# Six of 48 row pairs of the hidden state kept in SBUF and projected first, and the zero lanes of a copy written part by part

### What does this kernel compute?

```
def step(carry, xr):
    h, c = carry
    inp = jnp.concatenate([xr, h], axis=1)
    gates = lax.conv_general_dilated(inp, w_mid, (1,), 'SAME', ...) + b[None, :, None]
    i, f, g, o = jnp.split(gates, 4, axis=1)
    c2 = sigmoid(f) * c + sigmoid(i) * tanh(g)
    h2 = sigmoid(o) * tanh(c2)
    return ((h2, c2), h2)
...
y = jnp.einsum('oc,bchw->bohw', w_proj, feats)     # feats: forward and backward h
yn = (y - mu) * rsqrt(var + EPS)                   # statistics over all images and pixels
return relu(gamma * yn + beta) + x
```

### What was edited?

Two edits that do not touch each other's data.

1. *Pairs kept.* `KEPT = 3`. A tensor `shared` of 9216 floats per lane is allocated ahead of everything. h of pairs 0 to 2 and 45 to 47 is stored to it (`h_kept`) and no longer to `h_rows`; since the two scans meet every pair at both ends of the loop, SP's loop over the steps has its first three and its last rounds written out. `wp` is loaded after SP's first round of the recurrence. The projection takes the six kept pairs first, from `h_kept` and without a load, then pairs 3 to 44 through the four buffers; its first three turns of four pairs are written out on SP, PE, ACT and DVE. The arithmetic is the same, and each row lands in y and in the statistics where it did before.
2. *Zero lanes.* POOL's two DMAs of 24 x 2 rows of 48 KB at the start are gone. After each of the 48 copies of 48 lanes stands a DMA of 2 rows of 48 KB of zeros, for the same part and half.

So that `shared` fits, buffers of later blocks are cut from it: `x_in`, `wt`, `spare`, `h1p`, `h1d`, one of the four `acc`, and `zeros`. Their sizes and use are as before, their addresses are not.

```
+KEPT = 3
+KEPT_PX = 2 * B * W
+SHARED = 2 * KEPT * KEPT_PX
...
-                    sp.dma_start(h_rows[two, own, e if d == 0 else 1 - e], h_new[e][own]).then_inc(h_stored[e], 16)
+                    row = e if d == 0 else 1 - e
+                    if isinstance(two, int) and not KEPT <= two < H // 2 - KEPT:
+                        to = h_kept[own, two if two < KEPT else two - H // 2 + 2 * KEPT, row]
+                    else:
+                        to = h_rows[two, own, row]
+                    sp.dma_start(to, h_new[e][own]).then_inc(h_stored[e], 16)
...
             body(0, first=True)
-            with sp.Fori(1, STEPS // 2 - 2) as i:
+            sp.dma_start(wp[:], w_proj).then_inc(wp_loaded, 16)
+            for i in range(1, KEPT + 1):
+                body(i)
+            with sp.Fori(KEPT + 1, STEPS // 2 - KEPT) as i:
+                body(i)
+            for i in range(STEPS // 2 - KEPT, STEPS // 2 - 2):
                 body(i)
...
-            zeros = bass.AP(tensor=none.tensor, offset=none.offset, ap=[[0, X_PARTS], [0, 2], [1, 16 * B * W]])
-            for half in range(2):
-                gap = x_parts[:, HI * half + C:HI * half + HI].rearrange("n (s l) x -> n s (l x)", s=2)
-                pool.dma_start(gap, zeros).then_inc(x_copied, 16)
+            zeros = bass.AP(tensor=none.tensor, offset=none.offset, ap=[[0, 2], [1, 16 * B * W]])
             for i in range(X_PARTS):
                 pool.wait_ge(h_ready, 8 * i + 1)
                 at = i % HB * PX + i // HB * X1_PART
                 for half in range(2):
                     pool.dma_start(x_parts[i, HI * half:HI * half + C],
                                    x_lanes[half, :, at:at + X1_PART]).then_inc(x_copied, 16)
+                    gap = x_parts[i, HI * half + C:HI * half + HI].rearrange("(s l) x -> s (l x)", s=2)
+                    pool.dma_start(gap, zeros).then_inc(x_copied, 16)
...
+        def pair_at(i, n):
+            if isinstance(i, int) and BUFS * i + n < HERE:
+                place = BUFS * i + n
+                return place if place < KEPT else place - HERE + H // 2
+            return i * BUFS + (n - KEPT)
...
+        def loads_before(i, n):
+            return i - sum(1 for j in range(SHORT) if BUFS * j + n < HERE)
...
+                    if isinstance(i, int) and BUFS * i + n < HERE:
+                        continue
+                    if not isinstance(i, int) or loads_before(i, n):
+                        sp.wait_ge(row_summed, TURN * (i - 1) + ROWS * (n + 1))
+                    sp.dma_start(h_in[n][:], h_rows[pair_at(i, n)]).then_inc(h_loaded[n], 16)
...
+                    if isinstance(i, int) and BUFS * i + n < HERE:
+                        h = h_kept[:, BUFS * i + n]
+                    else:
+                        h = h_in[n]
+                        if k % ROWS == 0:
+                            pe.wait_ge(h_loaded[n], 16 * (loads_before(i, n) + 1))
...
-        x_in = [sb(f"x_in{n}", [P, PART]) for n in range(BUFS)]
+        x_in = [carved(shared, n * PART, PART) for n in range(BUFS)]
...
-            sp.wait_ge(x_copied, 16 * (2 * PARTS + 2))
+            sp.wait_ge(x_copied, 16 * 4 * PARTS)
...
+        wt = carved(shared, 0, WCOLS)
+        H1 = (CH + 2) * WP
+        h1 = [carved(shared, WCOLS + H1 * n, CH + 2, WP) for n in range(4)]
+        h1p, h1d = h1[0:2], h1[2:4]
+        acc = [sb(f"acc{n}", [P, CPX]) for n in range(3)] + [carved(shared, WCOLS + 4 * H1, CPX)]
```

More of the change, by code:

```diff
@@ L76, with carved @@
 WCOLS = W_ZT + 1
+def carved(shared, at, *shape):
+    size = 1
+    for n in shape:
+        size *= n
+    flat = shared[:, at:at + size]
+    if len(shape) == 1:
+        return flat
+    if len(shape) == 2:
+        return flat.rearrange("p (a b) -> p a b", a=shape[0])
+    return flat.rearrange("p (n a b c) -> p n a b c", n=shape[0], a=shape[1], b=shape[2])
 def at_least(eng, sem, value):
@@ L82, in at_least, with recurrence @@
         eng.wait_ge(sem, value)
-def recurrence(nc, x_steps, w_gates, w_kinds, h_rows, x_lanes, x_parts, x_copied):
+def recurrence(nc, x_steps, w_gates, w_kinds, h_rows, x_lanes, x_parts, x_copied, h_kept, w_proj, wp, wp_loaded):
     STEPS = H
@@ L453, in _, with projection @@
                                    x_lanes[half, :, at:at + X1_PART]).then_inc(x_copied, 16)
-def projection(nc, h_rows, w_proj, y, stats):
+                    gap = x_parts[i, HI * half + C:HI * half + HI].rearrange("(s l) x -> s (l x)", s=2)
+                    pool.dma_start(gap, zeros).then_inc(x_copied, 16)
+def projection(nc, h_rows, h_kept, wp, wp_loaded, y, stats):
     ROWS, BUFS = 2, 4
     TURN = ROWS * BUFS
+    TURNS = H // TURN
+    HERE = 2 * KEPT
+    SHORT = -(-HERE // BUFS)
     with ExitStack() as ctx:
@@ L470, in projection, with row_at, turns @@
         block = ctx.enter_context(nc.Block())
+        def pair_at(i, n):
[3 more added lines that the diff above has]
+            return i * BUFS + (n - KEPT)
+        def row_at(i, k):
+            return pair_at(i, k // ROWS) * ROWS + k % ROWS
+        def loads_before(i, n):
+            return i - sum(1 for j in range(SHORT) if BUFS * j + n < HERE)
+        def turns(eng, body):
+            for i in range(SHORT + 1):
+                body(i)
+            with eng.Fori(SHORT + 1, TURNS) as i:
+                body(i)
         @block.sync
         def _(sp):
-            sp.dma_start(wp[:], w_proj).then_inc(wp_loaded, 16)
             def body(i):
                 for n in range(BUFS):
[L478 to L485, removed]
+                    if isinstance(i, int) and BUFS * i + n < HERE:
[3 more added lines that the diff above has]
+                    sp.dma_start(h_in[n][:], h_rows[pair_at(i, n)]).then_inc(h_loaded[n], 16)
+            turns(sp, body)
         @block.tensor
@@ L489, in _, with body @@
             pe.wait_ge(wp_loaded, 16)
-            def body(i, first):
+            def body(i):
                 for k in range(TURN):
-                    if k % ROWS == 0:
-                        pe.wait_ge(h_loaded[k // ROWS], 16 * i + 16)
+                    n = k // ROWS
+                    if isinstance(i, int) and BUFS * i + n < HERE:
[4 more added lines that the diff above has]
+                            pe.wait_ge(h_loaded[n], 16 * (loads_before(i, n) + 1))
                     at_least(pe, row_kept, TURN * (i - 1) + k + 1)
@@ L809, in marks_pe, with gather @@
         return 2 + B
-def gather(nc, cst, par, w1, place, folded, wt, packs, packs_stored, passes):
+def gather(nc, shared, cst, par, w1, place, folded, packs, packs_stored, passes):
     ORDER = [pair + HB * half for pair in range(HB) for half in range(2)]
@@ L830, in gather @@
         half_of = sb("half_of", [P, 2])
-        spare = sb("spare", [P, WCOLS])
+        wt, spare = (carved(shared, n * WCOLS, WCOLS) for n in range(2))
         ps_w = [ctx.enter_context(nc.psum_tensor(f"ps_w{n}", [P, 512], F32)) for n in range(2)]
@@ L997, in _, with bottleneck @@
                 program(1)
-def bottleneck(nc, y, out_lanes, wt, packs, passes, mask_rows, masks_stored):
+def bottleneck(nc, shared, y, out_lanes, packs, passes, mask_rows, masks_stored):
     NP, ND, NZ = len(P_IMAGES), len(D_UNITS), len(GROUPS)
@@ L1021, in bottleneck @@
         z = [sb(f"z{n}", [P, CPX]) for n in range(2)]
-        zeros = sb("zeros", [P, W])
+        zeros = carved(shared, WCOLS + 4 * H1 + CPX, W)
         ps1 = ctx.enter_context(nc.psum_tensor("ps1", [P, 4, 512], F32))
@@ L1450, in sb @@
             return ctx.enter_context(nc.sbuf_tensor(name, shape, dt))
-        x_copied = ctx.enter_context(nc.semaphore("x_copied"))
-        recurrence(nc, x_steps, w_gates, w_kinds, h_rows, x_lanes, x_parts, x_copied)
+        x_copied, wp_loaded = (ctx.enter_context(nc.semaphore(name)) for name in ("x_copied", "wp_loaded"))
+        shared = sb("shared", [P, SHARED])
+        wp = sb("wp", [P, 64])
+        h_kept = carved(shared, 0, 2 * KEPT, 2, B, W)
+        recurrence(nc, x_steps, w_gates, w_kinds, h_rows, x_lanes, x_parts, x_copied, h_kept, w_proj, wp, wp_loaded)
         sums = sb("sums", [P, HB])
@@ L1459, in build @@
         y = sb("y", [P, HB, H, W])
-        wt = sb("wt", [P, WCOLS])
         with ExitStack() as own:
             stats = own.enter_context(nc.sbuf_tensor("stats", [P, 6 * H], F32))
-            projection(nc, h_rows, w_proj, y, stats)
+            projection(nc, h_rows, h_kept, wp, wp_loaded, y, stats)
             cst = own.enter_context(nc.sbuf_tensor("cst", [P, CONSTS], F32))
@@ L1474, in prefetch @@
                     sp.dma_start(to[:], src).then_inc(loaded, 16)
-            residual(nc, y, stats, consts, norms, x_parts, x_copied, sums, folded, prefetch, w_mask, b_mask, mask_rows,
+            residual(nc, shared, y, stats, consts, norms, x_parts, x_copied, sums, folded, prefetch, w_mask, b_mask, mask_rows,
                      masks_stored)
             selection(nc, sums, folded, cst, ws, bs, par, loaded, place, passes)
```

(4 more changed lines are left out.)

25 lines of the change are left out of this document (10 added, 15 removed).

### Where does the old version spend its time?

One profiled execution on the slowest core, in us unless ns is written; L12 is line 12 of the kernel. 1 busy time (PEld: TensorE's weight loads), 2 busy tenths in 40 slices (PEclk: granted clock), 3 DMA queues, 4 the chain that ended last, 5 costly groups with the idle time before them and its releaser, 6 DMA issues. The chain is left out here.

```text
span 1778.2 us, 43899 instructions
## 1 busy us (share of the span) xinstructions
PE 1623.9 (91%) x16562; PEld 1218.2 (69%) x16562; DVE 1385.7 (78%) x2200; ACT 1273.6 (72%) x2343; POOL 80.3 (5%) x138
## 2 busy tenths in 40 slices
PE   2999999999999999999999676468999999999996
PEld 2999999999999999999999522134333333333332
DVE  2777777777777777777777455865999999999996
ACT  1888888888888888888888544804666666666663
POOL 2000000000000000000000000000000000000000
PEclk9999999999999999999999899657999999999998
DMA  6566656565666666565666598910333333333333
GB/s 198 133 176 162 166 158 165 156 167 156 167 174 165 163 161 165 158 166 156 166 172 169 185 381 332 406 40 25 76 74 77 74 75 75 75 73 77 75 76 70
DMA packets 96779, 261.55 MB, mean 147 GB/s; under 512 B 21960, under 2 KB 27996, under 8 KB 96604
## 3 DMA queue, kind: packets, MB, share of 16 engines
q1 hardware_dynamic: 86680, 224.58, 42.4%
q0 software_dynamic: 9376, 35.40, 9.7%
q10 hardware_dynamic: 644, 0.49, 0.1%
HBM read 131.75 MB, written 89.80 MB: 125 GB/s over the span
## 5 line engine op out<-in xcount | busy, mean ns | idle before, releaser
L266 PE MATMUL gates<-state,w_high 64*128 64x384 f32 x4608 | 504.9, 337 | 0.0
L1382 DVE SCALAR_TENSOR_TENSOR acc<-h1d,wt,acc 128x768 f32<-128x768 f32 x480 | 483.3, 1017 | 25.9 <-ACT acc L1293 12.7
L266 PEld LDWEIGHTS gates<-state,w_high 64*128 64x128 f32 x4608 | 417.1, 185 | 0.0
L1160 PE MATMUL psd<-h1p,wt 64*64 64x384 f32 x3456 | 300.9, 487 | 11.3 <-ACT h2p L1325 11.3
L266 PE MATMUL gates<-x_both,w_high 64*128 64x384 f32 x2304 | 237.5, 338 | 35.3 <-DVE w_low L382 35.3
L266 PE MATMUL gates<-state,w_low 64*128 64x384 f32 x2304 | 267.8, 337 | 0.0
L1160 PEld LDWEIGHTS psd<-h1p,wt 64*64 64x64 f32 x3456 | 126.1, 132 | 186.7 <-issue 172.6
L266 PEld LDWEIGHTS gates<-x_both,w_high 64*128 64x128 f32 x2304 | 207.6, 186 | 35.2 <-issue 35.2
L319 ACT ACTIVATE sig_f<-gates 48x384 f32<-48x384 f32 x384 | 187.0, 487 | 37.7 <-PE gates L266 32.9
L266 PEld LDWEIGHTS gates<-state,w_low 64*128 64x128 f32 x2304 | 208.8, 185 | 0.0
L413 DVE TENSOR_TENSOR h_new<-sig_o,tanh_c 128x384 f32<-128x384 f32 x192 | 107.2, 559 | 122.2 <-ACT tanh_c L337 122.2
(11 more groups left out here) (138 smaller groups left out, 1549.1 us busy)
## 6 DMA issues: line engine op xcount, KB each, us to landing
x_taps<-x_both SPq DMA_DIRECT2D x192, 195.5 KB, 3.1
x_raw<-x_steps SPq DMA_DIRECT2D x192, 192.0 KB, 3.2
h_rows<-h_new SPq DMA_DIRECT2D x192, 192.0 KB, 2.7
h_in<-h_rows SPq DMA_DIRECT2D x48, 768.0 KB, 6.2
x_last<-x_both SPq DMA_DIRECT2D x192, 98.0 KB, 2.9
x_in<-x_parts SPq DMA_DIRECT2D x24, 768.0 KB, 8.6
out<-y SPq DMA_DIRECT2D x48, 336.0 KB, 5.3
out<-z POOLq DMA_DIRECT2D x48, 336.0 KB, 5.7
```

Of the source, the lines that this page charges most:

```text
L266: return nc.tensor.matmul(gates[p][d][:, m, 0:NH], w[own, n, m, :], moving[own], start=start, stop=stop)
L1160: mm = nc.tensor.matmul(psd[64 * m:64 * m + 64, i, 0:NH], wt[own, to:to + 64], h1[own, dy + 4 * m:dy + 4 * m + 4, dx:dx + W], start=(tap = ...
L1382: nc.vector.scalar_tensor_tensor(a, window(h1d[d % 2], tap), par(D_UNITS[s], TAP + tap), a, ALU.mult, ALU.add).then_inc(acc_done if tap == ...
```

### What were the times without the change?

| | us |
|---|---|
| median of 3 runs | 1782.24 |
| lowest, highest | 1781.21, 1783.23 |
| the profiled execution, its own time | 1780.0 |
| its span | 1778.2 |

### Did it help?

Faster: a run takes 1.3% less time than it did.

| | before | after |
|---|---|---|
| median, us | 1781.72 | 1759.23 |
| lowest, highest | 1780.24, 1783.23 | 1756.39, 1761.66 |
| runs | 4 | 4 |
| the profiled execution, its span | 1778.2 | 1757.4 |

The ratio of after to before is 0.9873, with a 95% interval of 0.9856 to 0.989. The change makes the kernel 22.5 us faster; 26.6 were forecast, and 1759.2 lies inside the range of 1751 to 1763. One run of experiment 2 took 2081.45 us at a mean granted clock of 0.74, where all other runs here have 0.94 to 0.97; it is left out of that experiment's ratio.

A forecast was written before the change was run, and what follows sets the result against it. PE bounds the recurrence, PE and DVE the bottleneck, loads the projection; the start waits for kinds. 1780.0 - 16.0 (start) - 10.6 (kept pairs) = 1753.4, plus 2.24 for the median: 1755.6 us, range 1751 to 1763.

The forecast's parts named there:

- Start: Before the first step: without the zero writes, kinds lands by 16.3 and PE starts at 19.2, not 35.27; gain 16 us.
- the bound of 16.3: At the start: largest gain in us, if kinds lands in the fastest 2.3 us and PE starts at 19.0.
- Rival A: At the start: something else holds kinds back, leaving the projection's gain and perhaps some of the start; 1769 us, chance 0.05.
- The zero writes in their new place: In the recurrence: 48 DMAs of 96 KB on POOL cost nothing, as x_raw has 5 us of cover.
- two signs for the zero writes: In the recurrence: longer than 966 us would blame the new zero writes; no new DVE wait for x_raw or sig_o was expected.
- the mild form of rival C: In the recurrence: one row too many on an engine, 0.3 us stall per part, 7 us; 1763 us, chance 0.06.
- The full form: In the recurrence: four rows hold one engine 8 us, 3 us stall at each of 24 parts; 1828 us, chance 0.03.
- The kept pairs: In the projection: six pairs without loads, 1.3 us lost to PE's low clock, then 37 loads at 2.02; gain 10.6 us.
- Rival B: In the projection: PE starts its written-out code late or at the low clock, gaining only 5 us; 1761 us, chance 0.09.
- The moved buffers: In later blocks: new addresses cost nothing; 10 ns per DVE tap either way would be 4.8 us.
- The sum: Whole kernel: 1780.0 - 16.0 - 10.6 = 1753.4 us, forecast as 1755.6 since the median lies 2.24 above the profiled execution.
- the forecast's own case: Whole kernel: the forecast with its own bounds, 1751 to 1760 us, chance 0.75.

The follow-up runs named there:

- experiment 2: Only the kept pairs, with the zeros in two large DMAs at the start as in the kernel before: 1766.3 us, ratio to before 0.9921.
- experiment 7: The changed kernel with all zeros in the two large DMAs of before, issued when the first h is ready: 1764.01 us, ratio to before 0.9911.
- experiment 3: The kernel before with only the zeros written part by part, in 2 rows of 48 KB: 1772.06 us, ratio to before 0.9958.
- experiment 4: The changed kernel with every zero write issued twice, the second into a tensor that nothing reads: 1876.64 us, ratio to before 1.0539.
- experiments 1 and 5: The changed kernel with each zero write in 16 rows of 6 KB (first: 1750.56 us) or in 4 rows of 24 KB (second: 1748.21 us).
- experiment 8: The changed kernel with zero writes in 16 rows and four kept pairs instead of six: 1753.24 us, ratio to before 0.9847.
- experiment 6: The changed kernel with zero writes in 16 rows, plus 72 unread PE products after the recurrence: 1751.55 us, ratio to before 0.9845.

### Why was the prediction right, and where not?

**Start: right.** The last of kinds was to land at 16.3, PE to begin at 19.2; it was 16.0 and 18.79. The gain was 16.48, just above the bound of 16.3. x_last came in time, with PE's group for it 2.70 us after the first, as before. Experiment 2 brings the wait back with the writes, and experiment 7 moves it with them. Rival A is out.

**The zero writes in their new place: the step that failed.** The prediction took nothing for them because x_raw had 5 us of cover. It did not look at x_last, the transfer with the least. In the trace of before:

```profile
514.51 1.24 SPq L201 DMA_DIRECT2D x_last<-x_both  x2
...
518.73 0.52 PE L266 MATMUL gates<-x_last,w_low 64*128 64x384 f32 x4
```

The second x_last is issued at about 515.1, lands 2.9 us later at 518.0 and is used at 518.73. That is 0.7 us of cover and not 5 (the weight load ahead of it, which is what stands in the kernel after, starts at 518.56: 0.5). Both numbers were in the trace; I had followed only the transfers that SP issues in the same microseconds as POOL, and had counted the zero writes as over when x_taps and x_last are issued, 4.5 us later. They are not: the rows of the part shown run until 522.99, 7 us after the last write was issued. Two rows behind each other on an engine, the 4.0 us that the prediction let pass, are what happened (2 x 1.8, and 1.2 between them). What it left out is that the first row starts only 3.2 us after POOL's issue, and what SP issues at its end.

What is shown by experiment is that the length of the rows decides: 48 KB 7.3 us of stall (9.5 in experiment 3), 24 KB 0.6, 6 KB 0.8, and twice the number of 48 KB rows 128. That SP's issue is held until a row ends is shown by the 0.13 us between the two ends. Argued and not shown is the step between, that x_raw's and sig_o's pieces wait behind a row on its engine until SP's queue there has no room. x_raw's landing time of up to 8.2 us in the kernel after, where 3.2 is the median, fits with it. The prediction had named two signs for the zero writes: of these, a recurrence longer than 966 us came, and a new wait for x_raw or sig_o on DVE did not, since the wait was PE's for x_last and x_taps.

The Trainium skill's rule on how many engines carry a transfer ("DMA: Bandwidth & Descriptors", under "Why a DMA increments its semaphore by 16 and not by 1") was weighed there and its consequence left out of the sum. By that rule each write sits on two engines, and the trace agrees: two of its rows are under way at once and never more, in all 24 parts. That the second write of a part follows the first instead of running beside it, also when four writes are issued (experiment 4), is in the packets alone. It was worth a term of its own.

In size the outcome is the mild form of rival C, 0.3 us at each part and 7 us in all, which had 6 in 100. The agreement of the size is luck: C got its 0.3 from one row too many against x_raw's 5 us, and the stall came at x_last. The full form was not far: experiment 4 is it. C wanted four rows on one engine, 8 us, for it; there two engines were held for 9.5.

**The kept pairs: right in mechanism, 1.1 us short.** 9.5 us against 10.6, because the fifth load's pair started later. The low clock lasted longer than the 2.6 us read from the kernel before. From the windows of the kernel after, PEclk third from last:

```profile
999.00:1001.00 2.00, 2.00 (x8) 0.81 (x6) 1.00 (x2) 0.57 (x2) 0.00 (x0) 0.50 1.03 427
1001.00:1003.00 2.00, 2.00 (x12) 0.89 (x10) 1.08 (x2) 1.30 (x3) 0.00 (x0) 0.86 1.02 427
```

PE began at 995.49 at the lower of its levels (1.2 GHz) and stayed there for about 6 us, so it lost 3.0 us and not 1.3. That is the whole miss: 20.6 us from the last h to the fifth load's pair, where 1019.6 - 1000.66 = 18.9 had been reckoned. Then 37 loads at 2.00, as forecast. In the other executions the low clock lasted 4 us (experiments 1 and 5) to 6 (experiment 8), with the same instructions ahead of it. PE's written-out code started without delay, beside SP's first load. Rival B is the direction of this miss, at a fifth of its price (1.1 of 5.6 us).

**The moved buffers: right.** DVE's taps and PE's are as long as before.

**The sum.** 16.5 instead of 16.0, -7.3 instead of 0, 9.5 instead of 10.6. The largest error is one wait that took the place of another. In the profiled executions the miss is 5.8 us and not 3.6: they were to come to 1753.4, and it was 1759.2. The 2.24 us that the forecast added, because the median before lay so far above the profiled execution, did not come back after the change, where both are 1759.2. That 1759.2 lies inside the range is owed to the room that had been given to B and C, and to luck: the forecast's own case, without any stall, ran to 1760 as well.

### What carries over to other kernels?

A transfer that is moved beside a steady loop has to be set against the transfer of that loop with the least time to spare, for as long as it is under way and not only when it is issued. Long rows are cheap where nothing small is waited for and dear where something is: here the same 4.7 MB cost 16 us ahead of the loop's first step, 14 in one go behind its first step, 7 in 48 pieces of two rows, and less than 1 in 48 pieces of four or sixteen. The best version is the changed kernel with the zero writes in 4 or 16 rows, at 1748 to 1751 us.

### What did the runs show of the hardware?

- Two sets of 48 KB rows in the same step do not cost twice but 17 times as much as one (128 us against 7.3); about 40 of the 128 are PE at the lower clock behind the waits.
- A 48 KB row from DRAM to DRAM is one packet of 1.8 us, and two or four POOL writes of two rows each, issued in the same step, never had more than two rows under way: 5.2 us in the mean for four rows, 9.5 for eight.
- Two SP issues grew from 1.22 to 2.52 us and more while only two rows of zeros were under way: the issuing engine stood, not just its transfer, and went on 0.13 us after a row's end in 19 of 24 parts.
- After a pause of some 8 us, PE's granted clock stayed at 0.50 for 4 to 6 us of continuous products, different in each execution; with 72 products in the pause whose sums nothing reads it was 1.00 from the first (experiment 6).
